# Accumulating fetches in attention issued five and four tiles ahead, in place of four and three

**Profile.** How to read it: one execution, slowest core, us unless ns; L and a number is a source line. 1 busy time by engine, 2 the same in 40 slices (tenths; PEclk the granted TensorE clock), 3 DMA queues, 4 the chain that set the end, 5 groups by cost and what they waited for, 6 DMA issues and landing times.

```text
span 743.1 us, 16672 instructions
## 1 busy us (share of the span) xinstructions
PE 630.2 (85%) x4871; PEld 483.5 (65%) x4872; DVE 506.8 (68%) x981; ACT 421.0 (57%) x886; POOL 335.3 (45%) x396
## 2 busy tenths in 40 slices
PE   2499999947546999999999945999899999878997
PEld 2388888835345787778787832666666666656775
DVE  8545544416784888888888857778777788765653
ACT  4133333313665778787878734777777777743310
POOL 4422222038347777776777624445353441232200
PEclk9999999977856999999999995999999999999999
DMA  6156666539593323232332234354443432000112
GB/s 228 56 163 219 204 222 204 190 61 139 122 366 114 111 88 113 90 108 91 107 99 99 90 118 118 68 105 74 96 81 88 85 84 57 2 1 30 56 58 85
DMA packets 34719, 83.44 MB, mean 112 GB/s; under 512 B 4413, under 2 KB 4413, under 8 KB 33918
## 3 DMA queue, kind: packets, MB, share of 16 engines
q1 hardware_dynamic: 23518, 55.24, 22.0%
q0 software_dynamic: 11168, 27.79, 17.7%
HBM read 59.43 MB, written 23.59 MB: 112 GB/s over the span
## 4 chain that ended last, share of the span: by engine, by line
PE 53%; DVE 14%; DMA 11%; POOL 10%; issue 8%; ACT 2%; DVEq 1%; ACTq 0%; SPq 0%; POOLq 0%
PE bank L1382 39%; DMA xs<-y_dram,row 9%; POOL xs L548 6%; PE bank L1534 4%; PE bank L1373 4%; DVE negm L1227 2%; DVE pT L1234 2%; PE bank L1557 2%; PE bank L1588 1%; POOL rstd L529 1%; POOL id L385 1%; PE bank L1508 1%; PE bank L1571 1%; DVE hT_lo L1175 1%; DVE st L971 1%
## 5 line engine op out<-in xcount | busy, mean ns | idle before, releaser
L588 POOL TENSOR_TENSOR w_lo<-w,w_hi 128x352 fp32r<-128x352 f32 x117 | 107.3, 945 | 50.2 <-ACT w_hi L756 50.1
L819 ACT ACTIVATE prob<-bank,negm 128x512 f32<-128x512 f32 x128 | 87.0, 687 | 42.6 <-DVE negm L1227 40.1
L1227 DVE TENSOR_REDUCE negm<-bank 128x1 f32<-128x512 f32 x128 | 81.7, 680 | 6.2 <-PE bank L1557 5.0
L1557 PE MATMUL bank<-kraw,xq 64*128 64x512 f32 x256 | 73.7, 649 | 13.4 <-ACT xq L807 13.4
L548 POOL DMA_INDIRECT xs<-y_dram,row x42 | 66.6, 1585 | 33.6 <-DMA y_dram<-ysb 23.1
L756 ACT ACTIVATE w_hi<-w 128x704 fp32r x78 | 61.8, 793 | 34.6 <-PE bank L1382 28.6
L527 POOL TENSOR_SCALAR ve<-mv 128x1 f32<-128x1 f32 x51 | 10.0, 195 | 143.0 <-DVE mv L1222 86.4
L1571 PEld LDWEIGHTS bank<-ident,prob 64*128 64x128 f32 x1024 | 38.7, 141 | 47.0 <-issue 47.0
L1588 PEld LDWEIGHTS bank<-pT,vraw 128*64 128x64 f32 x1024 | 56.7, 138 | 12.2 <-issue 12.1
L1588 PE MATMUL bank<-pT,vraw 128*64 128x128 f32 x1024 | 62.7, 276 | 0.0
L1571 PE MATMUL bank<-ident,prob 64*128 64x64 f32 x1024 | 46.5, 231 | 14.8 <-DVE pT L1234 13.2
(11 more groups left out here) (242 smaller groups left out, 1681.5 us busy)
## 6 DMA issues: line engine op xcount, KB each, us to landing
y_dram<-ysb SPq DMA_DIRECT2D x58, 256.0 KB, 2.1
w<-w1T_in SPq DMA_DIRECT2D x8, 704.0 KB, 4.4
craw<-ctxT_in SPq DMA_DIRECT2D x4, 1024.0 KB, 7.9
xs<-x_in SPq DMA_DIRECT2D x8, 512.0 KB, 5.0
xn_dram<-xn SPq DMA_DIRECT2D x4, 1024.0 KB, 5.0
kraw<-ctx_in SPq DMA_DIRECT2D x16, 256.0 KB, 2.6
vraw<-ctxT_in SPq DMA_DIRECT2D x16, 256.0 KB, 2.7
out<-res SPq DMA_DIRECT2D x16, 256.0 KB, 2.0
```

Source lines behind the costliest of these rows:

```text
L588: pool.tensor_tensor(buf(w1_lo, i, H2), first_weights(e, i), f32(buf(w1_hi, i, H2)), ALU.subtract).then_inc(w1_lo_pool, 1)
L819: sc.activation(prob[:, j * S:(j + 1) * S], score_bank(u, r), ACT.Exp, bias=negm[:, j:j + 1], accum_out=esum[:, i:i + 1]).then_inc(s_exp, 1)
L1227: v.tensor_reduce(negm[:, m % RING:m % RING + 1], score_bank(u, r), X, ALU.max, negate=True).then_inc(s_max, 1)
L1557: pe.matmul(score_bank(u, r), xq[head(r), t.b * D + i * P:t.b * D + (i + 1) * P], kraw[head(r), t.b * D:(t.b + 1) * D], start=True, stop=T ...
```

**Old kernel.**

| What | Value |
|---|---|
| Time, median of 3 | 744.96 us (744.94 to 745.24) |
| The profiled execution's own time | 744.9 us |
| Its span, first to last instruction | 743.1 us |
| TensorE busy | 630.2 us (85%) |
| VectorE busy | 506.8 us (68%) |
| ScalarE busy | 421.0 us (57%) |
| GpSimd busy | 335.3 us (45%) |
| Chain that ended last, share of `DMA xs<-y_dram,row` | 9% |
| The same, share of GpSimd's L548 (these fetches' issue) | 6% |
| GpSimd begins the scale of tile 2 at | 464.84 us |
| Busy of 12.00 us from 550 us: TensorE, VectorE, ScalarE, GpSimd | 11.05, 9.18, 8.93, 5.59 us |
| Granted clock of TensorE: 442 to 490 us, and 490 to 640 us | 0.79, 1.00 |

**Computes.**

```python
x = x + jnp.tanh(g_xattn[0]) * _L0_xattn_ref(_layernorm(x, axis=-1), itok, ctx, ctx, ctx)
x = x + jnp.tanh(g_ffn[0]) * _L0_ffn_ref(_layernorm(x, axis=-1), gate_w, gate_b, bias, w1, b1, w2, b2)
x = x + jnp.tanh(g_xattn[1]) * _L1_xattn_ref(_layernorm(x, axis=-1), ctx, ctx, gamma)
x = x + jnp.tanh(g_ffn[1]) * _L1_ffn_ref(_layernorm(x, axis=-1), W_base, b_base, W_router, A_w, B_w)

def _L0_ffn_ref(x, ...):            # x: 4 x 512 x 512
    top_scores, top_idx = jax.lax.top_k(xf @ gate_w.T + gate_b + bias, 2)
    gates = jax.nn.softmax(top_scores, axis=-1)
    ...
    out = jnp.einsum('td,te->td', y, comb)     # two experts' rows for each token

def _L1_xattn_ref(q, k, v, gamma):  # 8 heads of 64 rows, 512 columns
    qk = jnp.einsum('bhdq,bhdl->bhql', qh, kh) * scale
    sm = jax.nn.softmax(qk, axis=-1)
    ret = jnp.einsum('bhql,bhdl->bhdq', sm, vh)
    return gamma * ret.reshape(B, Dv, Lq)
```

**Patch.** Before the loop over the tiles, the first fetch of tile 4 and the second fetch of tile 3 are issued too. Inside it, pass t issues the first fetch of tile t + 5 and the second of tile t + 4. The number of fetches, their data and their waits on `comb2` stay as they are; calls for tiles past the last do nothing.

```diff
             both_rows(2)
             query_scale(1)
             first(3)
+            first(4)
+            second(3)
             for t in range(TT):
                 if t == 2:
                     pool.wait_ge(w_hi_done, 3)
                     pool.tensor_tensor(w_lo[:, w_half(1)], wraw[:, w_half(1)], f32(w_hi[:, w_half(1)]), ALU.subtract).then_inc(w_lo_done, 1)
                 if t + 2 < TT:
                     query_scale(t + 2)
-                first(t + 4)
-                second(t + 3)
+                first(t + 5)
+                second(t + 4)
                 if 1 <= t < TT - 1:
                     add_attention(t - 1)
```

**Forecast.** The prediction took a loop through statistics, query scale and second fetch to bound attention, with TensorE close behind; 744.96 us less 7.8 us (eleven passes) and 0.5 us (the pass before) gave 736.7 us, between 735.0 and 739.5 us.

**Effect.** Faster: a run takes 1.3% less time than it did.

| What | Before | After |
|---|---|---|
| Median on one chip, 4 executions each | 745.10 us (744.94 to 745.57) | 735.76 us (733.07 to 737.40) |
| Ratio, 95% interval | | 0.9871 (0.9847 to 0.9896) |
| The profiled execution's time, and its span | 744.9, 743.1 us | 733.07, 731.3 us |
| Mean granted clock of that execution | 0.949 | 0.949 |
| TensorE, VectorE, ScalarE, GpSimd busy | 630.2, 506.8, 421.0, 335.3 us | 629.5, 507.5, 420.7, 333.8 us |

The change makes the kernel 1.3% faster. The engines do the same work; the time was idle time. In the code after, lines behind the change stand two lower (VectorE's statistics L1217 for L1215, TensorE's L1603 for L1601).

The account below looks back on a forecast made before the run.

Parts of the forecast that it names:

- The loop as the bound: Attention stage: statistics, query scale and the next tile's second fetch, not an engine's work, hold each pass at 11.94 us.
- VectorE's wait for the fetches vanishes: Attention stage: VectorE's wait for second fetches, 20.5 us over ten tiles, should vanish; the gain is smaller, TensorE being close behind.
- A pass once the loop is open: Attention stage: each of eleven passes should fall from 11.94 to about 11.23 us, 7.8 us in all.
- The pass ahead of these eleven: Attention pass from 464.84 to 477.99 us, 13.15 us long: only 0.5 us taken from it, an estimate.
- What follows attention moves forward unchanged: The parts behind the attention stage should only start earlier, with no change of their own.
- The sum of 8.3 us: Whole kernel: the predicted gain, 7.8 us from eleven attention passes and 0.5 us from the pass before them.
- The feared loss: Start of attention's loop: late early fetches delay first passes while VectorE or TensorE holds 11.94 us; 747 us. Slower: chance 0.01.

**Why the prediction was right, and which of its sizes was off.**

The main cause is a closed loop from one tile to the next, as predicted. GpSimd executes in order: the scale of tile t + 2 waits for VectorE's statistics of that tile, behind it stood the issue of the second fetch for tile t + 3, and VectorE could not take the statistics of tile t + 3 before that fetch had landed, about 5.2 us after its issue had begun. In the pass from 549.98 us these parts are 3.29 us from the scale to the second fetch's issue, 5.22 us to its landing and 3.42 us to the next scale, 11.93 us together. Each pass had to last as long as this circle, 11.94 us on average, though TensorE needs only 11.02 us. With the second fetch one pass earlier the circle is no longer closed within a pass, and TensorE sets the pace: eleven passes fell from 131.39 to 121.68 us, by 9.7 us. The medians fell by 9.3 us (745.10 to 735.76) and, measured again, by 9.4 us (744.38 to 734.93). Single executions of a kernel spread by 4 to 7 us, so the medians do not resolve effects of a few tenths.

Point by point:

- **The loop as the bound: right, and shown from four sides.** With only the first fetches moved ahead, the second ones staying behind the scale, the kernel took 744.41 us against 744.38 us. With the old distances but both fetches issued ahead of the scale, it took 736.03 us. With GpSimd's addition of an earlier tile's attention moved from behind the fetches to between scale and fetches, each pass grew by 1.89 us and the kernel took 765.69 us. The same addition in the same place, with the second fetch four tiles ahead, gave 734.92 us against 745.97 us for the kernel before on the same chip: the gain of the change, undiminished.
- **VectorE's wait for the fetches vanishes, but the gain is smaller, as TensorE stands close behind: right.** VectorE waited 24.5 us in twelve passes for these fetches, and that wait vanished whole. Only 9.7 us came out of the eleven passes, since VectorE then waits for TensorE's transposes (15.9 us between 490 and 600 us, against 6.8 us between 490 and 610 us before), and TensorE was busy 99.56 of 100 us from 490 to 590 us, against 110.48 of 120 us from 490 to 610 us before.
- **A pass once the loop is open, forecast as 11.23 us: too long, the term that was mis-sized.** It was taken from two passes at the end of the stage of the kernel before. One of these, 609.38 to 620.59 us, held a slow record of VectorE: the scaling of the inverse sums, 0.23 to 0.30 us in the other passes, took 1.14 us beside GpSimd's addition. The kernel before shows both:

```profile
611.81 1.88 POOL L634 TENSOR_TENSOR xs<-xs,av 128x512 f32<-128x512 f32 x1
...
612.58 1.14 DVE L1245 TENSOR_SCALAR inv<-esum,tgg 128x8 f32<-128x8 f32 x1
```

  The other lies at the end of the stage, when no fetches are left, and the corresponding pass is still 11.23 us after the change (614.18 to 625.41 us); what makes it longer than the steady ones no run shows. Steady passes take 11.02 us. So eleven passes gave 9.7 us and not 7.8 us.
- **The pass ahead of these eleven, 0.5 us less: too little for the start of the stage.** The pass fell from 13.15 to 12.79 us in one trace of the changed kernel and only to 13.14 us in the other. But it also began earlier, at 463.76 and 463.52 us in place of 464.84 us, a gain that the forecast did not have. Together that is 1.4 and 1.3 us. TensorE's granted clock from 455 to 465 us was 0.67 in the kernel before and 0.84 in both traces of the changed one. It was 0.84 too with only the first fetches ahead, and 0.67 with the fetches ahead of the scale at the old distances. Why it rose earlier is not shown.
- **What follows attention moves forward unchanged: nearly.** From the last scale of attention to the first one of the next part took 21.61 us before and 21.08 us after. The sum of 8.3 us was 1.0 to 1.2 us below what the medians show, and 3.5 us below the 11.8 us between the two profiled executions.
- **The feared loss, that the fetches now issued ahead of the loop delay the first scale in it: did not come.** GpSimd did wait 3.09 us for the first fetch of tile 3 ahead of the loop, and was then still idle 1.15 us for the statistics.

The Trainium skill, "DMA: Bandwidth & Descriptors", section on the anatomy of one DMA issued from GpSimd, puts the fixed part of such a transfer at about 2.0 us; the trace of the changed kernel shows 4.7 to 7.3 us to landing for its accumulating fetches of 256 KB, and the kernel before 5.22 us for the one in the circle above. The measured duration is what sets the circle.

**What to carry to other kernels.**

When an engine waits for a transfer once per iteration, follow the wait backward until it comes to the same wait of the iteration before. If it does, the iteration is a circle, and its length is the sum of its parts; more distance for another transfer gave nothing here, and by the same reasoning, which no run tested, a faster engine outside the circle should give nothing either. Cut it at the issue: put the issue ahead of the wait that it doesn't need, or one iteration earlier, and expect back only the difference to the next bound, measured in a steady iteration and not in the drained ones at the end.

**What the runs showed of the hardware that had not been expected.**

A very small VectorE operation can be held until a GpSimd operation ends. The scaling of 128 x 8 numbers took 0.23 to 0.30 us in most passes; beside GpSimd's 128 x 512 addition it took 1.14 us in the kernel before and 1.43 us in the changed one, and beside its 128 x 1168 subtraction, in the run with the fetches ahead of the scale, 2.60 us. Each time its end fell within 0.04 us of GpSimd's end (613.72 and 613.69 us, 591.09 and 591.05 us, 483.56 and 483.54 us). VectorE's maximum over 512 numbers in PSUM ran beside the additions of other passes and was not held: two of them took 1.28 us together beside the addition of 579.94 us, and 1.25 to 1.29 us without one. With the addition begun 0.75 us earlier the held record was 0.23 us again, and that pass was about 0.5 us shorter.

By the Trainium skill, "SBUF — State Buffer", section "Who interferes with whom", a `tensor_scalar` of VectorE can run in a mode that takes the port pair shared with GpSimd, the later of the two then waits until the other's instruction is over, and a `tensor_reduce` never takes it on this chip. The traces agree in what they can show: the scaling is a `tensor_scalar` that started 0.77, 0.48 and 0.08 us behind GpSimd's operation and ended with it, and the maximum is a `tensor_reduce` that was not held. In which mode the scaling ran no trace shows, and as the maximum reads PSUM and the scaling SBUF, no run tells the kind of operation from the place of its input.
